# A two-layer graph network: the second layer's gathers per tile of edges, copied per step from a ring, and softmax groups of four quads

### What does this kernel compute?

```python
x_src = (node_embeddings @ W_src + b_src).reshape(num_nodes, H, D)      # H = 4, D = 32
x_dst = (node_embeddings @ W_dst + b_dst).reshape(num_nodes, H, D)
e = edge_emb[edge_type].reshape(-1, H, D)                                # 8 edge types
combined = leaky_relu(x_src[src] + x_dst[dst] + e, negative_slope=0.2)
logits = einsum('ehd,hd->eh', combined, att)
mx = segment_max(logits, dst)
ex = exp(logits - mx[dst])
sums = segment_sum(ex, dst)
attn = ex / maximum(sums[dst], 1e-12)
agg = segment_sum(x_src[src] * attn[..., None], dst)
```

### What does the change do?

`index1` now holds the source ids of the tiles (a new input, `srcT`), so the front of the kernel no longer turns and stores an index per step. GpSimd gathers each of the 831 tiles once into a ring `tiles` of 18 quads of tiles. It signals `landed` for a quad of tiles after waiting for its DMA semaphore, ahead of the last gather of the next quad. ScalarE copies each step's tile from that ring into `rows` (ring of 12 quads, before 16), at the end of each turn, two quads ahead, at slots held in registers. Ring slots are worked out by GpSimd in the dense part of the first layer. A softmax group holds four quads, before eight, so a quad is summed 6 turns behind its edge, before 10; the bound buffers hold 2 quads, before 4; the gates have three buffers, before two.

```diff
-LQ = 8
-RQ = 16
+LQ = 4
+NQ = 8
+RQ, RT = 12, 18
+BQ1 = 2
+FORE = 2
@@ nodes0, sync
-                sp.dma_start(k.index1, k.d_index1).then_inc(index_in, 16)
+                sp.dma_start(k.index1[:, 0:sz.tiles], io["srcT"]).then_inc(index_in, 16)
+                sp.wait_ge(slotted, 1)
+                sp.dma_start(k.tile_block[2:3, :], slot_i).then_inc(index_in, 16)
@@ edges1, gpsimd
-                def gather(i, c):
-                    if i is not None or c >= RQ:
-                        pl.wait_ge(sums, nth(i, c - RQ + 1, 2))
+                def land(q):
+                    u, n = q % RT, min(QS, sz.tiles - q * QS)
+                    before = QS * ((sz.quads + RQ0 - 1 - u) // RQ0) if u < RQ0 else 0
+                    pl.wait_ge(rows_in[u], 16 * (before + QS * (q // RT) + n))
+                    pl.sem_inc(landed, QS)
+
+                far = (QS + sz.nb) // QS
+                for q in range(sz.tile_quads):
+                    if q >= RT:
+                        pl.wait_ge(expanded, min(q - RT + 1 + far, sz.quads))
                     apart(pl, k.passed)
-                    for t in range(QS):
-                        r = c % RQ * QS + t
+                    for t in range(min(QS, sz.tiles - q * QS)):
+                        if t == QS - 1 and q:
+                            land(q - 1)
                         nc.gpsimd.indirect_dma_start(
-                            rows[:, r, :], None, k.d_table1,
-                            bass.IndirectOffsetOnAxis(ap=index1[:, c * QS + t:c * QS + t + 1], axis=0))\
-                            .then_inc(rows_in[c % RQ], 16)
+                            tiles[:, q % RT * QS + t, :], None, k.d_table1,
+                            bass.IndirectOffsetOnAxis(ap=index1[:, q * QS + t:q * QS + t + 1], axis=0))\
+                            .then_inc(rows_in[q % RT], 16)
@@ edges1, scalar
+                def expand(c):
+                    if c % 4 == 0:
+                        held["slots"] = load_steps(nc, k, ET.Activation, 2, c * QS, 4)
+                        _, held["last_tiles"] = nc.values_load_multi_w_load_instructions(
+                            k.tile_block[0:1, c * QS + QS - 1:(c + 4) * QS:QS], engines=(ET.Activation,), min_val=0,
+                            max_val=sz.tiles - 1)
+                    if c >= RQ:
+                        act.wait_ge(sums, 2 * (c - RQ + 1))
+                    act.wait_ge(landed, held["last_tiles"][c % 4] + 1)
+                    for t in range(QS):
+                        last = A.copy(rows[:, c % RQ * QS + t, :].unsqueeze(1), tiles[:, bass.ds(held["slots"][c % 4 * QS + t], 1), :])
+                    last.then_inc(expanded, 1)
...
+                    if c % LQ == 0 and live(m):
+                        n = m // LQ
+                        act.wait_ge(maxed, n + 1)
+                        if n >= 1:
+                            act.wait_ge(back, n)
                         A.activation(ext[:, :], below[:, :], ACT.Exp).then_inc(exps, 1)
+                        A.copy(k.tops[0:HL, n:n + 1, :], top[n % 2][:, 0:P:P - 1].unsqueeze(1)).then_inc(kept, 1)
+                    if live(c + FORE):
+                        expand(c + FORE)
@@ edges1, tensor: edge(c), called as edge(c + 1) in turn c
-                    pe.wait_ge(rows_in[c % RQ], 16 * QS * (c // RQ + 1) if i is None else i * (16 * QS) + 16 * QS * (c // RQ + 1))
+                    pe.wait_ge(expanded, c + 1)
```

More of the change, by code:

```diff
@@ L173, in __init__ @@
         self.retired = []
-        self.gathered0 = [ctx.enter_context(nc.semaphore(f"gathered0{u}")) for u in range(RQ0)]
-        self.gathered = [ctx.enter_context(nc.semaphore(f"gathered{u}")) for u in range(RQ)]
+        self.gathered = [ctx.enter_context(nc.semaphore(f"gathered{u}")) for u in range(RT)]
         self.meta_in = ctx.enter_context(nc.semaphore("meta_in"))
@@ L555, in on_vector @@
         v(V.tensor_copy(k.part[:, :], no[:, :]))
-        for j, (dst, ps) in enumerate(((k.code, p_c), (index1, p_s), (k.index0, p_b))):
+        for j, (dst, ps) in enumerate(((k.code, p_c), (k.index0, p_s))):
             for u in range(2):
@@ L991, in load_steps @@
         k.tile_block[which:which + 1, bass.ds(s0, n)], engines=(eng,), min_val=0,
-        max_val=(k.sz.nb if which else k.sz.tiles) - 1, skip_runtime_bounds_check_because="clamped where it is worked out")
+        max_val=(k.sz.tiles, k.sz.nb, RT * QS)[which] - 1, skip_runtime_bounds_check_because="clamped where it is worked out")
     return vals
@@ L1494, in nodes0 @@
         types_out, types_in = sem("types_out"), sem("types_in")
-        index_in = sem("index_in")
+        index_in, place, slotted = sem("index_in"), sem("place"), sem("slotted")
+        tile_f, low = cut([1, sz.steps]), cut([1, sz.steps])
+        slot_i = cut([1, sz.steps], I32)
         x1_out, rows_out = [sem(f"x1_out{u}") for u in range(2)], [sem(f"rows_out{u}") for u in range(2)]
@@ L1530, in _ @@
                 sp.wait_ge(types_in, 16)
-                sp.wait_ge(index_in, 16)
+                sp.wait_ge(index_in, 32)
+            @block.gpsimd
+            def _(pl):
+                G = nc.gpsimd
+                p = Chain(pl, place)
+                ring = RT * QS
+                p(G.tensor_copy(tile_f, k.tile_block[0:1, :]))
+                p(G.tensor_scalar(slot_i, tile_f, 1.0 / ring, None, ALU.mult))
+                p(G.tensor_copy(low, slot_i))
+                p(G.tensor_scalar(low, low, -float(ring), None, ALU.mult))
+                p(G.tensor_tensor(tile_f, tile_f, low, ALU.add))
+                p(G.tensor_scalar(low, tile_f, 0.0, float(ring), ALU.is_lt, ALU.mult))
+                p(G.tensor_tensor(tile_f, tile_f, low, ALU.add))
+                p(G.tensor_scalar(low, tile_f, float(ring), -float(ring), ALU.is_ge, ALU.mult))
+                p(G.tensor_tensor(tile_f, tile_f, low, ALU.add))
+                G.tensor_copy(slot_i, tile_f).then_inc(slotted, 1)
             @block.vector
@@ L1856, in edges1 @@
     W = W1
-    NQUAD = S // QS
+    GS = LQ * QS
+    HL = H1 * GS
+    LAG = LQ + 2
+    TURNS = S // QS + LAG + 2
     with ExitStack() as ctx:
@@ L1862, in edges1 @@
         cut = Carve(k.pair)
+        tiles = cut([P, RT * QS, W])
         rows = cut([P, RQ * QS, W])
-        bound = [cut([P, 4 * QS, W]) for u in range(2)]
-        node = [sb(f"node{u}", [P, LQ * QS * P], BF16) for u in range(2)]
-        gate = [sb(f"gate{u}", [P, P + 1]) for u in range(2)]
+        bound = [cut([P, BQ1 * QS, W]) for u in range(2)]
+        node = [sb(f"node{u}", [P, NQ * QS * P], BF16) for u in range(2)]
+        gate = [sb(f"gate{u}", [HL, P + 1]) for u in range(3)]
         att = sb("att", [P, D])
@@ L1870, in edges1 @@
         prod = sb("prod", [P, QS, D])
[L1871 to L1875, removed]
+        lg = [sb(f"lg{u}", [P, H1, GS]) for u in range(2)]
+        fwd = sb("fwd", [HL, P])
+        top = [sb(f"top{u}", [HL, P]) for u in range(2)]
+        below = sb("below", [HL, P])
+        ext = sb("ext", [HL, P])
         unpart, ones = sb("unpart", [P, 1]), sb("ones", [P, 1])
@@ L1885, in edges1 @@
         node_in = [sem(f"node_in{u}") for u in range(2)]
-        gate_in = [sem(f"gate_in{u}") for u in range(2)]
+        gate_in = [sem(f"gate_in{u}") for u in range(3)]
         rows_in = k.gathered
@@ L1892, in edges1, with live @@
         kept, bound_out = sem("kept"), [sem(f"bound_out{u}") for u in range(2)]
[L1893 to L1901, removed]
+        vec, landed, expanded = sem("vec"), sem("landed"), sem("expanded")
+        def live(c):
+            return 0 <= c < sz.quads
         with nc.Block() as block:
@@ L1922, in emit, with load_nodes @@
[L1922 to L1929, removed]
+                def load_nodes(c):
+                    u, g = c // NQ % 2, c // NQ
+                    if c >= 2 * NQ:
+                        sp.wait_ge(oht_built, c - NQ)
+                    for d, a, b in ((k.d_node, 0, BN), (k.d_type8, BN, P)):
+                        rows_of = d.rearrange("(g s) e -> g (s e)", s=NQ * QS)[g:g + 1, :]
+                        sp.dma_start(node[u][a:b, :], rows_of.broadcast_to([b - a, NQ * QS * P])).then_inc(node_in[u], 16)
@@ new lines, in load_gates @@
+                def load_gates(c):
+                    u, g = c // LQ % 3, c // LQ
+                    if g >= 3:
+                        sp.wait_ge(maxed, g - 2)
+                    sp.dma_start(gate[u][:, :], k.d_gate[g * GS:(g + 1) * GS, :].unsqueeze(0).broadcast_to([H1, GS, P + 1]))\
+                        .then_inc(gate_in[u], 16)
+                load_nodes(0)
+                load_gates(0)
+                link_loads(nc, k, sp, GS)
+                load_gates(LQ)
+                for c in range(TURNS):
+                    if c % NQ == 0 and live(c + NQ):
+                        load_nodes(c + NQ)
+                    if c % LQ == 0 and live(c + 2 * LQ):
+                        load_gates(c + 2 * LQ)
@@ L1957, in _, with turn @@
```

(108 more changed lines are left out.)

129 lines of the change are left out of this document (48 added, 81 removed).

### What does the profiler show before the change?

How to read it: one execution, slowest core, us unless ns; L and a number is a source line. 1 busy time by engine, 2 the same in 40 slices (tenths; PEclk the granted TensorE clock), 3 DMA queues, 4 the chain that set the end, 5 groups by cost and what they waited for, 6 DMA issues and landing times. The chain is left out here.

```text
span 2956.2 us, 48707 instructions
## 1 busy us (share of the span) xinstructions
PE 2356.5 (80%) x12121; PEld 1798.3 (61%) x12121; DVE 2318.4 (78%) x5827; ACT 1413.0 (48%) x4324; POOL 1802.4 (61%) x1904
## 2 busy tenths in 40 slices
PE   4894999999999999998699767777767666766667
PEld 1342777777777777776445356666656666666655
DVE  7654899999999999999678547777667776677668
ACT  2541555555555555555467554333334333334347
POOL 2003777777777777774300177777777777777645
PEclk9876999999999999999799978888888888888868
DMA  6677766677777777774211343333333333333241
GB/s 125 151 220 212 209 205 203 202 207 204 202 208 205 203 207 204 205 205 117 78 24 34 70 91 82 76 86 85 85 86 84 74 86 86 85 85 84 51 66 45
DMA packets 254366, 386.99 MB, mean 131 GB/s; under 512 B 70994, under 2 KB 169852, under 8 KB 250382
## 3 DMA queue, kind: packets, MB, share of 16 engines
q0 software_dynamic: 86432, 239.62, 30.5%
q1 hardware_dynamic: 132944, 130.82, 17.4%
q10 hardware_dynamic: 34718, 13.43, 1.9%
HBM read 342.74 MB, written 40.92 MB: 130 GB/s over the span
## 5 line engine op out<-in xcount | busy, mean ns | idle before, releaser
L1941 POOL DMA_INDIRECT pair<-d_table,pair x884 | 840.7, 951 | 518.5 <-issue 249.9
L1135 POOL DMA_INDIRECT pair<-d_table,index x884 | 841.5, 952 | 278.2 <-issue 256.5
L2109 PE MATMUL e_p_x<-pair,iden 128*128 128x264 f32 x884 | 339.1, 471 | 310.4 <-issue 237.4
L2067 ACT COPY pair<-e_p_r 122x264 f32<-122x264 f32 x442 | 165.1, 374 | 635.0 <-PE e_p_r L2136 634.7
L1366 PE MATMUL e_p_x<-big,e_oht 128*128 x1768 | 455.1, 380 | 0.0
L1970 DVE SCALAR_TENSOR_TENSOR e_prod<-e_p_x,e_att 128x512 f32<-128x512 f32 x221 | 152.8, 691 | 297.3 <-PE e_p_x L2111 272.4
L2109 PEld LDWEIGHTS e_p_x<-pair,iden 128*128 128x128 f32 x884 | 158.1, 222 | 341.8 <-issue 295.9
L1366 PEld LDWEIGHTS e_p_x<-big,e_oht 128*128 128x128 f32 x1768 | 337.2, 191 | 46.4
L2111 PEld LDWEIGHTS e_p_x<-big,e_oht 128*128 128x128 f32 x1768 | 326.4, 228 | 45.3
L2111 PE MATMUL e_p_x<-big,e_oht 128*128 x1768 | 324.8, 315 | 0.0
L1312 ACT COPY e_bound<-e_p_r 122x272 f32<-122x272 f32 x442 | 164.5, 384 | 325.5 <-PE e_p_r L1390 293.7
(11 more groups left out here) (391 smaller groups left out, 4080.9 us busy)
## 6 DMA issues: line engine op xcount, KB each, us to landing
e_node<-d_node SPq DMA_DIRECT2D x28, 960.0 KB
e_node<-d_node SPq DMA_DIRECT2D x111, 240.0 KB
d_table<-pair SPq DMA_DIRECT2D x54, 360.0 KB, 4.0
pair<-d_table,index POOLq DMA_INDIRECT x884
pair<-d_table,pair POOLq DMA_INDIRECT x884, 2.5
e_feat<-in_edge_attr ACTq DMA_DIRECT2D x442, 16.0 KB
e_feat<-in_edge_attr SPq DMA_DIRECT2D x442, 16.0 KB
e_gate<-d_gate SPq DMA_DIRECT2D x84, 64.5 KB
```

Source lines behind the costliest of these rows:

```text
L1135: nc.gpsimd.indirect_dma_start(rows[:, c % RQ0 * QS + t, 0:3 * D], None, k.d_table0, bass.IndirectOffsetOnAxis(ap=k.index0[:, c * QS + t:c ...
L1941: nc.gpsimd.indirect_dma_start(rows[:, r, :], None, k.d_table1, bass.IndirectOffsetOnAxis(ap=index1[:, c * QS + t:c * QS + t + 1], axis=0))\
L2109: M(x[:, 2 * h:2 * h + 2, 0:W], k.iden[:, :], rows[:, r + 2 * h:r + 2 * h + 2, :], start=True, stop=False)
```

### How long did it take before?

| what | value |
|---|---|
| median of three runs | 2959.98 us (2948.46, 2959.98, 2964.49) |
| profiled execution: span | 2956.2 us (no separate device time of this execution is listed) |
| PE busy | 2356.5 us, 80% |
| DVE busy | 2318.4 us, 78% |
| ACT busy | 1413.0 us, 48% |
| POOL busy | 1802.4 us, 61% |
| second layer's gathers, first and last start | 1687.2 and 2796.1 us |
| DMA | 386.99 MB, 131 GB/s over the span |

### Faster or slower?

The edit cost 17.3% of the run time.

The kernel went from 2962.23 us (median of four runs) to 3467.15 us (3463.55 to 3498.11, four runs), a ratio of 1.1726 with a 95% interval of 1.1683 to 1.1769. The range of the prediction ended at 3130 us.

The account below looks back on a forecast made before the run. GpSimd bounds the pass before, a ScalarE-TensorE loop after: 221 quads at 5.3 us make 1175 us, 65 more than now; with none to 15 us of stalls, less the drain, about +60. Predicted 3015 us, range 2900 to 3130.

Parts of the forecast that it names:

- GpSimd bounds the pass before, and 53 fewer gathers are worth 67 us: Second layer's pass: GpSimd's gathers, 1.255 us apart, set the pace; dropping 53 of them saves 67 us.
- A loop through ScalarE and TensorE bounds the pass after: Second layer's pass: TensorE's edge of quad c+2 waits for ScalarE's evictions and four copies in turn c, closing a loop.
- 4.8 us for a quad at full clock: ScalarE-TensorE loop, second layer: edge, sums, evictions, copies and semaphores make 4.8 us, as long as GpSimd's new 4.72 per quad.
- The clock is half for 30% of the time, so the mix is 5.3 us: TensorE in the loop: granted clock 0.85, half some 30% of the time; about 5.3 us per quad, 1175 us for 221.
- 7.2 us for a turn wholly at half clock: ScalarE-TensorE loop: at half clock TensorE's 2.45 us double, to 7.2 us per quad.
- GpSimd's waits for landings add none to 15 us: Second layer's gathers: GpSimd stalls for landings while 960 KB broadcasts hold the queues, partly hidden behind the loop; none to 15 us.
- The drain gets 11 us shorter: Behind the second layer's last gather: the drain shrinks by four half-turns, some 11 us by estimate.
- the strongest way to the other side: Second layer's pass: TensorE keeps its clock, GpSimd's 4.72 us sets the pace; 2882 us, or 2900 with stalls; faster 0.27.

### Why was the prediction wrong: the loop was named, its clock was sized too small and its waits not at all?

The direction, slower, was right, and so was the mechanism. The size was not: 3015 us forecast, 3467 measured.

**GpSimd bounds the pass before, and 53 fewer gathers are worth 67 us.** Right. One kernel had the copies made three quads ahead, constant slots, and no wait of GpSimd for landings. It took 2894.9 us, 70.8 us below its reference of 2965.7 us, and from its first gather to its last 1045.3 us (1700.6 to 2745.9) in place of 1108.9. Constant slots take a quad of tiles near the right one, so this kernel does the same volume of work but doesn't compute the layer; it shows what the gathers are worth, and isn't one to use.

**A loop through ScalarE and TensorE bounds the pass after.** Right, and it is the main cause of the measured 505 us. ScalarE runs its program in order, so the copies for the next edge stood behind the evictions of the sums, and those stood behind the edge before. With the copies one turn further ahead, everything else the same, the kernel took 2996.2 us: 471 us came back. The Trainium skill says of this, in "TensorE: Matmul & The Clock Gate", in the table at its head, that ScalarE's queue is a strict FIFO; the traces agree, as in the changed kernel the copies start behind the second eviction (2102.36 and 2103.19 us, 2109.28 and 2112.08 us).

How long the loop is, part by part, against the forecast. The measured columns are means over the turns between 1900 and 2500 us of each timeline, from start to start, in us and rounded:

| part of a turn | forecast, full clock | changed kernel | changed kernel, TensorE's idle filled | changed kernel, constant slots (one run) |
|---|---|---|---|---|
| edge to sums | 1.80 | 3.22 | 1.97 | 2.60 |
| sums to first eviction | 0.65 | 0.93 | 0.68 | 0.78 |
| first to second eviction | 0.90 | 0.90 | 0.90 | 0.90 |
| second eviction to copies | 0.26 | 1.32 | 1.33 | 0.57 |
| copies to next edge | 1.21 | 1.01 | 0.97 | 1.01 |
| turn | 4.82 | 7.39 | 5.85 | 5.86 |

**4.8 us for a quad at full clock.** This step failed in the row from the second eviction to the copies, which was 1.06 us too small. The forecast had nothing there but the next instruction's start, and left out what stands ahead of the copies in ScalarE's program. Where nothing does, the row is 0.26 us, in every fourth turn with constant slots. ScalarE stands still for 2.4 us in every fourth turn, while it loads 20 registers; it gives some 0.5 us or more to a store in every second turn, which was issued every fourth quad before; and 0.3 us in every fourth turn go to the exponential of a softmax group. With TensorE's clock held at 1.00 by filler products, so that no clock term is left, these waits make up the difference, 5.78 us a quad over the pass (1719.7 to 2990.2 us for 220) against 4.8; the other rows cancel to within 0.1 us.

**The clock is half for 30% of the time, so the mix is 5.3 us.** This is the step that failed worst. It puts the clock at 0.5 us a quad, and the filling run shows 1.5 (7.39 against 5.85 us). The prediction took the share of time at half clock from the kernel before and spread it evenly over the turn. In the changed kernel TensorE idles for some 2 to 4.3 us in each turn; the clock is still full in much of that and half in most of the edge behind it, where it counts: 3.22 us on average for an edge of 1.8. The mean clock, 0.74, looks harmless beside that. With the idle stretches filled the kernel took 3143.1 us, 324 us less. The same page of the Trainium skill, in "HAM oscillation — how this bites in real kernels", describes a loop whose every pass waits, falls back to half clock and starts slow, and pays it each time. The trace agrees for the turns with the long idle stretch, of 4.3 us, where the clock fell to 0.50 before the edge began. In the three shorter ones between 2102 and 2129 us it differs: after 2.0 to 2.3 us of idle the clock was still 1.00, and it fell only within the edge (in the first of them 0.71 from 2104 to 2105 us, then 0.50).

The forecast also had 7.2 us for a turn wholly at half clock, and the pass took 7.24. That is a coincidence: the edge and the wait for the first eviction came to 4.15 us and not to 4.9, and ScalarE's 1.06 us, which the 7.2 doesn't hold, made up for it. Two of its sums are a few us off, 221 x 5.3 (1171, not 1175) and 2960 + 60 (3020, not 3015), which is little beside the miss.

The terms don't add. Constant slots alone gave back 327 us (one run), filling alone 324 and opening the loop 471, since a shorter wait also saves clock. With the loop open ScalarE's waits hardly lie on the path: constant slots were then worth 9 us at most, which can't be told from noise.

**GpSimd's waits for landings add none to 15 us.** Wrong in size, and hidden in the result by the loop, where they came to 31.8 us. With the loop open GpSimd waited 104.5 us for landings, 47 times, ahead of the last gather of a quad. That is more than the 67 us saved, and it fits the kernel with copies three ahead being still 1% slower than before. With constant slots besides, the wait was 108.2 us, and taking it out gave 93 us. The prediction had what the traces point to, the 960 KB broadcasts, and not the price: 97.8 of the 104.5 us are 27 waits of 1.1 to 5.5 us, each a few us behind one of the 28 broadcasts.

**The drain gets 11 us shorter.** About right. With groups of four, smaller bound buffers and three gates alone, and the gathers per step, 151.8 us lay between the start of the last gather and the end, in place of 160.1. As the first gather came 5.6 us later and the gathers took 2.3 us longer, nothing of it shows in the time: 2962.5 us, the same as before within 0.3%. In the changed kernel, what comes behind the last edge took 6.4 us less, while the first edge came 9.3 us later, which the prediction didn't have.

Of the strongest way to the other side, the 2882 us: 2894.9 us were reached, but only with the loop open and the message gone. Inside the loop TensorE's clock didn't hold by itself, as that way supposed; it took filler products.

What stays open: how much of the 505 us each of clock, register loads and stores would have by itself, as they feed each other; and whether a version that keeps the true slots can do without the message, as the semaphore to wait for then depends on a loaded value. That wasn't tried.

### What carries over to other kernels?

When work is moved onto an engine that runs its program in order, don't count its busy time; write down which turn of the consumer waits for which turn of the producer, and follow the chain round until it closes. If it closes within one turn, every wait inside, a register load or the issue of a store too, is paid at full price. One more turn of distance can take all of them off the path: here one constant was worth 471 us.

A mean granted clock must be read against the turn: look at the windows where TensorE works, not at the average. And an engine that bounds the pass shouldn't be given the duty of waiting for its own transfers; let the consumer wait. Here that was worth 93 us, in a kernel with constant slots.

### What did the runs show of the hardware?

- With some 2 to 4.3 us of idle in each turn, TensorE's granted clock fell to 0.50 in most of the edge behind it (587 ns a product of the first kind). With 4 or 12 small products put into the idle of each turn, the clock was 1.00 in the whole stretch from 1900 to 2500 us, and the same product took 413 ns.
- Loading 20 values into registers of ScalarE (16 slots and 4 tile numbers; the runs don't part them) held its queue for 2.4 us, where the 16 that VectorE loads hold it for about 0.5 us (10.2 us over 20 times, charged to its first scan). The profile shows both as "issue"; that they are the loads is read from where these stand in the program.
- A copy of 128x132 on ScalarE from SBUF to SBUF took 299 ns, and four of them 0.91 us; the prediction had put 1.06 us.
